# Regrouping the 64x64 matmuls of a convolution step, splitting the turning and pairing the maxima and scalings

### Which function is being tuned?

```python
# x: [8, 128, 128, 64]; _neighborhood stacks the nine 3x3-shifted views, zero padded
q = x @ Q_P;  k = _neighborhood(x) @ K_P;  v = _neighborhood(x) @ V_P
scores = einsum('bhwke,bhwe->bhwk', k, q) * mask
attn   = einsum('bhwk,bhwke->bhwe', softmax(scores), v)
t_in = t = x + attn
t = relu(conv3x3(t, ff1) + b1)      # 64 -> 64
t = relu(conv3x3(t, ff2) + b2)      # 64 -> 128
t = relu(conv3x3(t, ff3) + b3)      # 128 -> 64
return t_in + t
```

### What does the change do?

On TensorE, in the ordinary steps, `v_product`, both halves of the scores and the outer `quarters` now follow the inner `quarters` directly, and both sets of `wholes` come behind them; `mix` moves from behind the second tile of the third convolution to behind the third one; `turn` is split, its first half ahead of the first tile of the second convolution and its second half behind it. To fit, the near and far halves of `side_banks` change roles: scores 0 and `mix` use the far half, scores 1 and `v_product` the near one, and the second convolution's ODD tiles lie in the near half, its EVEN ones in the far half. The scores' maxima and the softmax scaling are taken in two instructions of eight patches each instead of four of four. ScalarE's copy of a part of the first convolution (`keep_u2`) and VectorE's work on it (`middle1`) are split by image, and the orders of work on ScalarE and VectorE are changed. Hunks with only the counters' arithmetic and the exchanged bank names are left out below.

```diff
@@ -146,10 +146,10 @@
         side_banks = pb("side_banks", [128, 4, 512])
         near_banks, far_banks = side_banks[:, 0:2], side_banks[:, 2:4]
         r_banks = conv_banks[:, 2:4]
-        score_banks = (near_banks, far_banks)
+        score_banks = (far_banks, near_banks)
 
         def conv2_bank(which, j):
-            return (conv_banks if j < 2 else side_banks)[:, bank_of(which, j % 2)]
+            return conv_banks[:, bank_of(which, j)] if j < 2 else side_banks[:, 2 * (which == EVEN) + j % 2]
 
         const_in = sem("const_in")
         w1_in = sem("w1_in")
...
@@ -463,8 +467,8 @@
 
             def wholes(k, outer, first, ahead=None):
 
-                for n, m in enumerate((0, 3) if outer else (2, 1)):
-                    for i in range(2):
+                for i in range(2):
+                    for n, m in enumerate((0, 3) if outer else (2, 1)):
                         if ahead and n == i == 1:
                             ahead()
                         for o in ((0,) if k == DRAIN else (0, 1)):
@@ -479,7 +483,9 @@
 
             def conv3_tile(G, k, j, ahead=None):
                 if j == 0:
-                    pe.wait_ge(dve_read, middle_read(RUN, EVEN) if G is FINAL else middle_read(G, CONV1))
+                    pe.wait_ge(dve_read, middle_read(RUN, EVEN) if G is FINAL else middle_read(G, CONV1, image=0))
+                elif j == 1 and G is not FINAL:
+                    pe.wait_ge(dve_read, middle_read(G, CONV1))
                 elif j == 2 and G is not FINAL:
                     pe.wait_ge(dve_read, outer_read(G, CONV1))
                 lo, hi = pairs3(k)
@@ -533,24 +539,23 @@
                     pe.wait_ge(dve_read, outer_read(G, CONV3))
                 elif j == 2:
                     if att == ASK:
-                        pe.wait_ge(probt_ready, b * 2 + 5)
-                    elif att == MIX:
-                        pe.wait_ge(y_ready, b * 2 + 4)
-                    pe.wait_ge(du_high, G * 2 + 2)
-                elif j == 3:
-                    if att == ASK:
                         pe.wait_ge(probt_ready, b * 2 + 6)
                     elif att:
                         pe.wait_ge(t_ready, b * 2 + 2)
+                        if att == MIX:
+                            pe.wait_ge(y_ready, b * 2 + 4)
+                    pe.wait_ge(du_high, G * 2 + 2)
                 for s in range(2):
                     for w in (w2h, w2l):
                         tap2(k, EVEN, j, LOWER, 1 - s, w, duh, s == 0 and w is w2h, False)
                         tap2(k, ODD, j, UPPER, s, w, duh, s == 0 and w is w2h, False)
 
-            def go_on2(G, k, j):
+            def go_on2(G, k, j, ahead=None):
 
                 pe.wait_ge(du_low, G * 2 + (j // 2 + 1))
                 for s in range(2):
+                    if ahead and s == 1:
+                        ahead()
                     even = tap2(k, EVEN, j, LOWER, s, w2h, dul, False, False)
                     odd = tap2(k, ODD, j, UPPER, s, w2h, dul, False, False)
                 even.then_inc(half_done, 1)
@@ -588,7 +593,7 @@
                 pe.wait_ge(r_ready, b * 2 + 2)
                 scores(b, 1)
                 for half in range(2):
-                    pe.wait_ge(prob_ready, b * GROUPS + (2 * half + 2))
+                    pe.wait_ge(prob_ready, b * 2 + (half + 1))
                     turn(b, half)
                 if b < 2:
                     pe.wait_ge(probt_ready, b * 2 + 2)
@@ -621,9 +626,10 @@
                 if att == ASK:
                     pe.wait_ge(r_ready, b * 2 + 6)
 
-            def await_turn(b):
-                pe.wait_ge(y_ready, b * 2 + 4)
-                pe.wait_ge(prob_ready, b * GROUPS + 3 * GROUPS)
+            def await_turn(b, half):
+                if half == 0:
+                    pe.wait_ge(y_ready, b * 2 + 4)
+                pe.wait_ge(prob_ready, b * 2 + (half + 5))
 
             def values_and_scores(b, att):
                 if att:
@@ -647,32 +653,42 @@
                     quarters(k, True, False)
                 else:
                     quarters(k, False, True)
-                    wholes(k, False, False, lambda: await_v(G, b, att))
                     if att:
+                        pe.wait_ge(dve_read, outer_read(G, ODD, 1))
+                        pe.wait_ge(y_ready, b * 2 + 2)
+                        pe.sem_inc(phase_begun)
                         v_product(b)
+                    if att == ASK:
+                        pe.wait_ge(dve_read, outer_read(G, EVEN, 1))
+                        pe.wait_ge(r_ready, b * 2 + 5)
+                        pe.sem_inc(phase_begun)
+                        masks(0)
+                        scores(b + 2, 0)
+                        pe.wait_ge(r_ready, b * 2 + 6)
+                        pe.sem_inc(phase_begun)
                     quarters(k, True, True)
                     if att == ASK:
-                        masks(0)
-                        scores(b + 2, 0)
                         pe.wait_ge(t_ready, b * 2 + 2)
                         pe.sem_inc(phase_begun)
                         masks(1)
                         scores(b + 2, 1)
+                    wholes(k, False, False)
                     wholes(k, True, False)
                 conv3_tile(G, k, 0)
                 conv3_tile(G, k, 1)
+                conv3_tile(G, k, 2)
                 if att >= MIX:
                     if att == ASK:
                         pe.wait_ge(exp_done, b * GROUPS + (2 * GROUPS + 2))
                     mix(b + 1, 0)
                     mix(b + 1, 1)
-                conv3_tile(G, k, 2)
-                conv3_tile(G, k, 3, (lambda: await_turn(b)) if att == ASK else None)
+                conv3_tile(G, k, 3, (lambda: await_turn(b, 0)) if att == ASK else None)
                 if att == ASK:
                     turn(b + 2, 0)
+                begin2(G, k, 0, b, att)
+                go_on2(G, k, 0, (lambda: await_turn(b, 1)) if att == ASK else None)
+                if att == ASK:
                     turn(b + 2, 1)
-                begin2(G, k, 0, b, att)
-                go_on2(G, k, 0)
                 begin2(G, k, 1, b, att)
                 go_on2(G, k, 1)
                 end2(G, k, 0)
...
@@ -790,13 +807,12 @@
             def step(G, p, k, b, par, att):
                 if att == ASK:
                     keep_r(b + 2, 0)
+                    keep_r(b + 2, 1)
                 if p is not None:
                     relu_conv2(G, None, ODD, 1)
-                if att == ASK:
-                    keep_r(b + 2, 1)
-                if p is not None:
                     relu_conv2(G, None, EVEN, 1)
-                keep_u2(G, k)
+                keep_u2(G, k, 0)
+                keep_u2(G, k, 1)
                 if att == ASK:
                     exps(b + 2, 0)
                 relu_conv1(G, k)
@@ -808,10 +824,10 @@
                 u_high(G, k, 0)
                 if att == ASK:
                     exps(b + 2, 3)
-                u_high(G, k, 1)
                 if att >= MIX:
                     keep_y(b + 1, 0)
                     keep_y(b + 1, 1)
+                u_high(G, k, 1)
                 if att == ASK:
                     keep_turned(b + 2, 0)
                     keep_turned(b + 2, 1)
@@ -826,19 +842,20 @@
 
         @block.vector
         def _(dve):
-            def max_scores(b, g):
-                dve.wait_ge(scores_done, b * 8 + (4 * (g // 2) + 4))
-                nc.vector.tensor_reduce(negmax[:, g],
-                                        score_banks[g // 2][:, g % 2, 0:GROUP * KEYS].rearrange("q (a n) -> q a n",
-                                                                                                n=KEYS),
+            def max_scores(b, half):
+                dve.wait_ge(scores_done, b * 8 + (4 * half + 4))
+                nc.vector.tensor_reduce(negmax[:, 2 * half:2 * half + 2],
+                                        score_banks[half][:, :, 0:GROUP * KEYS].rearrange("q g (a n) -> q g a n", n=KEYS),
                                         AX_X, ALU.max, negate=True).then_inc(max_done, 1)
 
-            def scale(b, g):
-                dve.wait_ge(exp_done, b * GROUPS + (g + 1))
-                nc.vector.reciprocal(expinv[:, g], expsum[:, g]).then_inc(inv_done, 1)
-                dve.wait_ge(inv_done, b * GROUPS + (g + 1))
-                inv = expinv[:, g].rearrange("q (a o) -> q a o", o=1).broadcast_to([128, GROUP, KEYS])
-                nc.vector.tensor_tensor(prob[:, g], prob[:, g], inv, ALU.mult).then_inc(prob_ready, 1)
+            def scale(b, half):
+                groups = slice(2 * half, 2 * half + 2)
+                dve.wait_ge(exp_done, b * GROUPS + (2 * half + 2))
+                nc.vector.reciprocal(expinv[:, groups], expsum[:, groups]).then_inc(inv_done, 1)
+                dve.wait_ge(inv_done, b * 2 + (half + 1))
+                p = prob[:, groups].rearrange("q g a n -> q (g a) n")
```

(85 more changed lines are left out.)

### What does the profiler show before the change?

One profiled execution on the slowest core, in us unless ns is written; L12 is line 12 of the kernel. 1 busy time (PEld: TensorE's weight loads), 2 busy tenths in 40 slices (PEclk: granted clock), 3 DMA queues, 4 the chain that ended last, 5 costly groups with the idle time before them and its releaser, 6 DMA issues.

```text
span 2114.2 us, 61688 instructions
## 1 busy us (share of the span) xinstructions
PE 2053.2 (97%) x23866; PEld 1229.9 (58%) x23866; DVE 1856.8 (88%) x2756; ACT 1068.6 (51%) x3021; POOL 17.2 (1%) x28
## 2 busy tenths in 40 slices
PE   4899999999999999999999999999999999999997
PEld 3565555655565655655656655655656665665544
DVE  4698899899899899899889899899889899889885
ACT  3555555455455455455455455455455455455421
POOL 3000000000000000000000000000000000000000
PEclk9899999999999999999999999999999999999998
DMA  5555454454454454454455454454455454455432
GB/s 144 132 160 148 157 167 143 153 171 141 151 171 144 151 174 141 151 173 144 150 168 145 151 170 147 151 167 149 150 172 142 151 172 147 149 168 155 138 126 85
DMA packets 286054, 320.89 MB, mean 152 GB/s; under 512 B 87802, under 2 KB 220218, under 8 KB 279482
## 3 DMA queue, kind: packets, MB, share of 16 engines
q1 hardware_dynamic: 285982, 319.92, 50.0%
HBM read 150.23 MB, written 33.82 MB: 87 GB/s over the span
## 4 chain that ended last, share of the span: by engine, by line
PE 91%; DVE 5%; ACT 1%; issue 1%; DMA 1%; SPq 0%; DVEq 0%; ACTq 0%
PE conv_banks L496 31%; PE conv_banks L458 15%; PE conv_banks L521 13%; PE side_banks L521 13%; PE side_banks L439 5%; PE side_banks L418 4%; PE conv_banks L398 3%; PE side_banks L427 3%; PE side_banks L449 3%; PE side_banks L410 1%; DVE work L945 1%; ACT relued L766 1%; ACT prob L708 1%; DVE tf L852 0%; DVE negmax L831 0%
## 5 line engine op out<-in xcount | busy, mean ns | idle before, releaser
L496 PE MATMUL conv_banks<-dodd,w3f 128*64 128x512 f32 (+2 forms) x1616 | 492.9, 582 | 11.2 <-DVE work L912 9.5
L496 PE MATMUL conv_banks<-deven,w3f 128*64 128x512 f32 (+2 forms) x1616 | 496.7, 585 | 2.2 <-DVE prob L841 2.2
L708 ACT ACTIVATE prob<-side_banks,negmax 128x100 f32<-128x100 f32 x1024 | 341.7, 363 | 293.1 <-DVE negmax L831 293.1
L458 PE MATMUL conv_banks<-dt,w1f 128*64 128x256 f32 (+2 forms) x4128 | 395.5, 381 | 2.7 <-ACT rq L720 2.6
L458 PEld LDWEIGHTS conv_banks<-dt,w1f 128*64 128x64 f32 (+1 forms) x4128 | 224.3, 135 | 186.7 <-issue 99.5
L496 PEld LDWEIGHTS conv_banks<-dodd,w3f 128*64 128x64 f32 x1616 | 149.3, 138 | 246.3 <-issue 222.2
L945 DVE TENSOR_TENSOR work<-side_banks,work 128x1024 f32<-128x1024 f32 (+1 forms) x130 | 153.3, 1226 | 110.6 <-PE side_banks L521 110.6
L496 PEld LDWEIGHTS conv_banks<-deven,w3f 128*64 128x64 f32 x1616 | 147.8, 137 | 153.9 <-issue 114.2
L708 ACT ACTIVATION_READ_ACCUMULATOR prob<-side_banks,negmax 128x1 f32 x1024 | 230.3, 225 | 0.0
L720 ACT COPY rq<-conv_banks 128x512 f32<-128x512 f32 x128 | 74.0, 582 | 305.7 <-PE conv_banks L398 305.7
L725 ACT COPY probt<-side_banks 100x1024 f32<-100x1024 f32 x128 | 124.2, 1020 | 177.9 <-PE side_banks L427 177.9
(11 more groups left out here) (92 smaller groups left out, 3184.6 us busy)
## 6 DMA issues: line engine op xcount, KB each, us to landing
xk<-x_keys SPq DMA_DIRECT2D x65, 800.0 KB
xc<-x_bands SPq DMA_DIRECT2D x65, 650.0 KB, 4.9
xr<-x_bands SPq DMA_DIRECT2D x260, 128.0 KB, 2.9
dodd<-dodd SPq DMA_DIRECT2D x65, 512.0 KB, 3.0
out<-work SPq DMA_DIRECT2D x64, 512.0 KB, 2.7
xs<-x_bands SPq DMA_DIRECT2D x130, 128.0 KB, 3.1
dt<-dt SPq DMA_DIRECT2D x65, 256.0 KB, 4.9
deven<-deven SPq DMA_DIRECT2D x65, 256.0 KB, 3.1
```

Source lines behind the costliest of these rows:

```text
L458: mm = nc.tensor.matmul(bank[(LOWER, UPPER)[o], n * 256 + lo * 64:n * 256 + hi * 64], w1f[i][rows, m, s, o * C:o * C + C], dt[rows, lo + s ...
L496: mm = nc.tensor.matmul(bank[rows, lo_ * 128:hi_ * 128], w3f[:, m, s, odd * C:odd * C + C], source[:, lo_ + s // 2:hi_ + s // 2, m], start ...
L708: last = nc.scalar.activation(prob[:, g, a], score_banks[g // 2][:, g % 2, a * KEYS:(a + 1) * KEYS], ACT.Exp, bias=negmax[:, g, a:a + 1], ...
```

### How fast was the old version?

| | |
|---|---|
| measured time, median of 3 runs (lowest to highest) | 2117.69 us (2116.01 to 2118.15) |
| the profiled execution's own time | 2115.95 us |
| its span | 2114.2 us |
| TensorE (PE) busy | 2053.2 us, 97% of the span |
| VectorE (DVE) busy | 1856.8 us, 88% |
| ScalarE (ACT) busy | 1068.6 us, 51% |
| weight loads (PEld) busy | 1229.9 us, 58% |
| mean granted TensorE clock | 0.992 |
| chain that ended last | PE 91%, DVE 5%, ACT 1%, issue 1%, DMA 1% |

### What did the forecast say?

TensorE's order of work was taken as the bound: 0.44 us lost, up to 0.1 more, less 0.1, leaves 0.4 us a step. Over 60 steps that is 24 us, so 2118 less 24 gives 2094 us, range 2079 to 2112.

### Did it help?

The edit saved 1.5% of the run time.

The changed kernel takes 2084.36 us (median of 4 runs, 2083.89 to 2084.63); the kernel before took 2116.85 us beside it (2113.26 to 2118.15). The ratio is 0.9848, with a 95% interval of 0.9833 to 0.9863: 1.5% faster, 32.5 us. The forecast was 2094 us, in the right direction, with the measured time inside its range and the gain about a third larger than the 24 us said.

What follows compares the result with a forecast made beforehand.

Steps and rivals of the forecast that it cites:

- What bounds the kernel: Whole kernel: TensorE, busy 97% of the span with 91% of the chain; only shortening its order of work counts.
- The size of the first part's loss: First convolution's inner quarters and wholes: 3.09 us against 2.65 us for one run of each, 0.44 us over.
- the wait for the copies: TensorE's mid-run wait for ScalarE's copy, part of the 0.44 us; the new order removes it, copies being long done.
- The waits of the new order: Ahead of values and scores: added waits and semaphore increments, with a second entry into the turning, together 0.1 us against.
- shorter waits for the scores: At the scores, which wait for less in the new order: up to 0.1 us more gained.
- The number of steps: Of 64 steps, four keep the old order; 60 gain 0.4 us each, 24 us in all.
- The way to the other side: Before turning: mixing ends 1.9 us later; if exponentials are delayed too, TensorE stalls some 1 us a step, 2154 us.

### Why was the prediction right, and where its terms were off?

**Main cause.** The kernel got 32.5 us faster, and the largest part, 16 to 19 us, came because the first convolution's 64-row and 128-row matmuls no longer alternate: two changes fewer between the two kinds in each of 60 steps. Put back two at a time in the changed kernel, with the same work, two changes cost 0.32 us a step (0.17 us of step time and 0.15 us of a wait for VectorE that they covered), and two more another 0.27 us; the times were 2094.4 and 2111.2 us against 2084.4 us. An ordinary step gained 0.447 us in all (31.45 to 31.00 us). The rest lies in shorter waits: 5.7 us in the second bands of the image pairs (about 1 us of it the changes again), 1.4 us in the steps at the start of a pair, and, in part unattributed, what an ordinary step gained beyond the changes. The Trainium skill, "TensorEngine Tiling (Array Packing)", section "Key Properties", says that changing the array's tiling mode drains TensorE; these runs agree in that each change costs time, about 0.3 us for there and back at this kernel's sizes.

**What bounds the kernel: right.** The forecast took TensorE's order of work alone to count. The time fell by what TensorE's starts moved, and the chain went to 96% TensorE. Pairing VectorE's maxima and scalings took 0.5 us of its busy time out of a step (28.49 us with fours in the changed kernel, 27.97 us with the pairing) and changed no ordinary step: with fours put back a step was 31.00 us again.

**The size of the first part's loss: right; its division: not given.** The first part of the step, a run of 16 matmuls of 64 rows (quarters) and one of 16 of 128 rows (wholes), was read as 3.09 us, where such runs cost 0.87 and 1.78 us elsewhere, 0.44 us too much, put down to a wait for ScalarE's copy and the changes between 64-row and 128-row matmuls together. The trace of the kernel before has the wait as 0.38 us without a weight load, but with the wait alone moved out of mid-run in the kernel before, the part fell only to 2.95 us: 0.14 us for the wait, 0.30 us for the changes. And of the 0.14 us only 0.065 us reached the step, because VectorE's addition of x held the second scores. That the new order would end the wait for the copies was right: they are done at 1004.50 us there, before VectorE has emptied the last tiles (1004.76 us).

**The waits of the new order: foreseen, a little too small.** The forecast set an estimated 0.1 us for added waits and the second entry into the turning against up to 0.1 us of shorter waits for the scores. Measured: the first masks and scores became 0.23 us shorter (1.09 to 0.86 us, as the second masks, which wait for VectorE's addition of x, no longer follow them directly), while 0.14 us before the first masks (VectorE still emptying tiles) and 0.15 us before the second ones (VectorE still adding x) were added; the turning's second entry costs 0.045 us (step 30.955 us with the turning in one piece). The forecast's terms (0.44 us lost, up to 0.1 us more, 0.1 us against) make 0.44 us at most, which it took as 0.4; 0.447 us was measured. The pieces that the runs separate add up to less, 0.31 to 0.36 us with the changes at 0.27 to 0.32; the remaining 0.1 us isn't attributed, and the closeness of the net figure is in part luck.

**The number of steps: the term that was mis-sized.** The forecast took 60 steps at 0.4 us and nothing from elsewhere, 24 us. The 52 ordinary steps that can be compared gave 23.2 us, where 0.4 us each would have been 20.8. But the four steps that keep the old order were said to gain nothing, and three of them gained 0.46 us each. There the wait for ScalarE's copy had stood fully open: with that wait alone moved in the kernel before, they fell from 33.12 to 32.29 us. In the changed kernel their inner part became 0.91 us shorter (3.68 to 2.77 us), as ScalarE now makes its two copies one behind the other, and 0.44 us came back ahead of the third convolution, as a wait for VectorE's work on the first one. The second band of each pair has shorter third-convolution tiles, so VectorE's scaling came late there; TensorE's wait for it before the turning, 0.55 us idle in the second of the rows

```profile
1130.96 0.27 PE L496 MATMUL conv_banks<-dodd,w3f 128*64 128x128 f32 x1
1132.05 1.04 PE L496 MATMUL conv_banks<-deven,w3f 128*64 128x512 f32 x6 [0.55 <-DVE prob L841]
```

of the kernel before, is gone. By the starts it cost 0.98 us: 1.09 us lie between these two rows, and 0.11 us between the same two of an earlier tile (1128.59 and 1128.70 us). These four steps gained 1.43 us each, 0.98 us of it between the start of the third convolution and the turning, so the wait accounts for that part. Which piece of the new order took the wait away isn't settled; splitting the turning is not it (30.17 us with the turning whole). The end of the run gave 3.7 us, of which 1.4 lie in the last four full steps and 2.3 in the short last step, where TensorE's clock recovered sooner after a wait than in the kernel before; that stretch took 34.8 to 37.5 us across the traces whatever the edit, so it is luck and not the change. Against this the start grew by 2.6 us, and nothing in the forecast spoke of it. Ahead of the first step the chain runs from engine to engine, and an instruction twice as long delays the next engine's start: in each of three bands the stretch from the second scores to the first turning took 5.1 to 5.2 us instead of 4.24, and with maxima and scalings by fours put back it took 4.24 us again.

**The way to the other side did not come.** It was a stall before the turning, from mixing later and exponentials later. Mixing did end later, by 2.1 us and not the 1.9 said (18.80 against 16.66 us after the step's start). But ScalarE's second copy of the mixed pixels ended at 1021.76 us, some 0.9 us before TensorE's waiting matmuls were due. A slow side was real, but elsewhere: with VectorE's addition of x put back behind two transforms, TensorE waited 2.54 us a step for it and the kernel took 2273 us. The regrouping pays only with the addition of x moved ahead on VectorE.

### What carries over to other kernels?

Where matmuls of 64 and of 128 rows alternate, count the changes and price them by the starts of equal runs with and without a change behind them; here two cost about 0.3 us, which TensorE's busy share of 97% in both kernels did not show, and sorting the work by kind was worth more than curing the wait that the profile named. Before moving a wait, ask which later wait would end last instead: moved alone, the wait of 0.14 us gave 0.065 us. Lengthening VectorE's instructions helped nothing in the steps, where it has slack, and cost 0.9 us a band at the start of the run, where the engines take turns.

### What did the runs show of the hardware that was not expected?

Entering 128-row matmuls from 64-row ones cost 0.13 us (the same masks and scores took 0.99 and 0.86 us), and a pair of changes 0.27 to 0.32 us; the 0.27 us is free of waits. In the kernel before, from one 64-row run to the next with no wait between them, the first weights were loaded 0.22 to 0.43 us ahead of their matmul; behind a change of rows they were loaded only with it.

In the run with the addition of x put back, an idle stretch of about 2.5 us on TensorE went two ways, with the same work and the same wait. In 21 of the 52 ordinary steps the step took about 35.1 us; in one of them (34.9 us) the mean granted clock was 0.66 over the 4 us from 1064 us. The other 31 took 33.6 us; in one of them the granted clock stayed at 1.00 (1098 to 1107 us). What chooses between the two was not tried.
